# Relative attention in smaller pieces, with three kept and three fetched buffers of position scores

## The edit

Pieces are split and some move. The three adds of `sum` and the mixing go from VectorE to GpSimd (for the last batch the mixing stays on VectorE). The keys are copied once from PSUM with their bias, into a buffer `c.KB` that shares memory with `c.XN`, and masked four times from there in pieces of their own (`m0`, `m1`). Silu by ScalarE's Silu becomes Exp on ScalarE, 1 + E on GpSimd, a reciprocal on VectorE and a product on GpSimd, in buffers that share memory with `c.XT` and `c.Y`. Means and variances become pieces. The mixing's pieces stand in the first half of a step, the masks in the second. The kept buffers go from 2 to 3, the fetched ones from 4 to 3, and the DRAM buffers between them from 4 to 6.

```diff
-NU, NK = 2, 4
+NU, NK, ND = 3, 3, 6
...
-    begin = ("sum", "sum_dev", "x2", "dev", "xn", "xnt", "q0", "q1", "k0", "k1", "v")
-    finish = ("heads", "out", "y_dev", "x3", "x3t", "f0", "f1", "f2", "f3", "soft", "fexp", "silu", "coef", "mix",
-              "o_dev", "store")
+    begin = ("sum", "sum_mom", "sum_dev", "x2", "x2_mom", "dev", "xn", "xnt", "q0", "q1", "k0", "m0", "k1", "m1", "v")
+    finish = ("heads", "out", "y_mom", "y_dev", "x3", "x3t", "f0", "f1", "f2", "f3", "soft", "fexp", "coef", "recip")
+    close = ("mul", "mixa", "mixb", "mixc", "o_mom", "o_dev", "store")
...
-        half[step, 0] = [starting.pop(0)] if starting else []
-        half[step, 1] = [ending.pop(0)] if ending else []
+        half[step, 0] = [starting.pop(0)] if starting and step % H1 else []
+        masks = [starting.pop(0)] if starting and starting[0][0][0] == "m" else []
+        half[step, 1] = masks + ([ending.pop(0)] if ending else [])
+        if closing:
+            half[step, 0].append(closing.pop(0))
+        if half[step, 1] and half[step, 1][-1][0] == "coef":
+            half[step, 1].append(("one", half[step, 1][-1][1]))
+        if half[step, 1] and half[step, 1][-1][0] == "recip":
+            closing += [(name, half[step, 1][-1][1]) for name in close]
...
+    c.E = (c.XT, c.Y)
...
-        flat = k.shift_dram[j].rearrange("a c -> (a c)")[T:T + T * T]
+        flat = k.shift_dram[w % ND].rearrange("a c -> (a c)")[T:T + T * T]
...
-        if step % H1 == H1 - 4 and b + 2 < B:
+        if step % H1 == H1 - 2 and b + 2 < B:
             join(b + 2)
...
+def add_sums(e, k, c, p):
+
+    name, b = p
+    if name != "sum":
+        return
+    a = c.A[:, 0]
+    e.wait_ge(c.joined, 64 * (b + 1))
+    e.tensor_tensor(a[:, 0], a[:, 0], a[:, 1], ALU.add)
+    e.tensor_tensor(a[:, 2], a[:, 2], a[:, 3], ALU.add).then_inc(c.sum_step, 1)
+    e.wait_ge(c.sum_step, 2 * b + 1)
+    e.tensor_tensor(a[:, 0], a[:, 0], a[:, 2], ALU.add).then_inc(c.sum_step, 1)
+
+
+def mix(e, k, c, p):
+
+    name, b = p
+    if name == "one":
+        e.wait_ge(c.f_silu, b + 1)
+        for t in range(2):
+            i = e.tensor_scalar(c.E[t][:, :, :], c.E[t][:, :, :], 1.0, None, ALU.add)
+        i.then_inc(c.closed, 1)
+    if name == "mul":
+        e.wait_ge(c.inverted, b + 1)
+        for t in range(2):
+            i = e.tensor_tensor(c.E[t][:, :, :], c.E[t][:, :, :], c.PRE[:, :, t * D:(t + 1) * D], ALU.mult)
+        i.then_inc(c.closed, 1)
+    if name == "mixa":
+        e.wait_ge(c.closed, 5 * b + 2)
+        e.wait_ge(c.coef_made, b + 1)
+        if b:
+            e.wait_ge(c.out_sent, 16 * b)
+        for n in range(NT):
+            e.tensor_scalar(c.FY[:, n, :], c.E[0][:, n, :], c.coef[:, 0, n:n + 1], None, ALU.mult)
+            i = e.tensor_scalar(c.E[1][:, n, :], c.E[1][:, n, :], c.coef[:, 1, n:n + 1], None, ALU.mult)
+        i.then_inc(c.closed, 1)
+    if name == "mixb":
+        e.wait_ge(c.closed, 5 * b + 3)
+        e.tensor_tensor(c.FY[:, :, :], c.FY[:, :, :], c.E[1][:, :, :], ALU.add).then_inc(c.closed, 1)
+    if name == "mixc":
+        e.wait_ge(c.closed, 5 * b + 4)
+        e.tensor_tensor(c.FY[:, :, :], c.FY[:, :, :], c.x3[:, :, :], ALU.add).then_inc(c.closed, 1)
...
-        if name == "silu":
-            e.activation(c.PRE[:, :, :], c.PRE[:, :, :], ACT.Silu).then_inc(c.f_silu, 1)
-            e.preload_act_table_set("natural_log_exp_and_others")
+            for t in range(2):
+                i = e.activation(c.E[t][:, :, :], c.PRE[:, :, t * D:(t + 1) * D], ACT.Exp, scale=-1.0, bias=zero)
+            i.then_inc(c.f_silu, 1)
...
-            if w >= NK:
-                e.wait_ge(c.fetched[w % NK], 16 * (w // NK))
-            e.dma_start(k.shift_dram[w % NK].rearrange("(p n) c -> p (n c)", p=P),
+            if w >= ND:
+                e.wait_ge(c.fetched[(w - ND) % NK], 16 * ((w - ND) // NK + 1))
+            e.dma_start(k.shift_dram[w % ND].rearrange("(p n) c -> p (n c)", p=P),
...
+            at = 2 + 5 * copy
+            if copy:
+                e.wait_ge(c.km_made, 2 * b + 1)
+            e.tensor_scalar(c.KB, c.j_ps, c.cols[:, at:at + 1], None, ALU.add).then_inc(c.j_read, 1)
+        if name in ("m0", "m1"):
+            copy = int(name[1])
             if b >= 2:
                 e.wait_ge(c.s_made, 4 * H1 * (b - 1))
-            at = 2 + 5 * copy
+            e.wait_ge(c.j_read, J["k0" if copy == 0 else "k1", b] + 1)
             for r in range(NR):
-                t = e.tensor_scalar(c.KM[:, b % 2, copy, r, :], c.j_ps, c.cols[:, at:at + 1], c.mask[:, r:r + 1],
-                                    ALU.add, ALU.mult)
-            t.then_inc(c.j_read, 1)
+                t = e.tensor_scalar(c.KM[:, b % 2, copy, r, :], c.KB, c.mask[:, r:r + 1], None, ALU.mult)
+            t.then_inc(c.km_made, 1)
...
+        if name == "recip":
+            e.wait_ge(c.closed, 5 * b + 1)
+            for t in range(2):
+                i = e.reciprocal(c.E[t][:, :, :], c.E[t][:, :, :])
+            i.then_inc(c.inverted, 1)
+        if b == B - 1:
+            mix(e, k, c, p)
```

More of the change, by code:

```diff
@@ L1185, in rel_plan @@
 def rel_plan():
-    begin = ("sum", "sum_dev", "x2", "dev", "xn", "xnt", "q0", "q1", "k0", "k1", "v")
-    finish = ("heads", "out", "y_dev", "x3", "x3t", "f0", "f1", "f2", "f3", "soft", "fexp", "silu", "coef", "mix",
-              "o_dev", "store")
-    before, half, starting, ending = {}, {}, [], []
+    begin = ("sum", "sum_mom", "sum_dev", "x2", "x2_mom", "dev", "xn", "xnt", "q0", "q1", "k0", "m0", "k1", "m1", "v")
+    finish = ("heads", "out", "y_mom", "y_dev", "x3", "x3t", "f0", "f1", "f2", "f3", "soft", "fexp", "coef", "recip")
+    close = ("mul", "mixa", "mixb", "mixc", "o_mom", "o_dev", "store")
+    before, half, starting, ending, closing = {}, {}, [], [], []
     for step in range(WORK + LEAD + 3):
@@ L1203, in rel_plan @@
             ending += [(name, w // H1) for name in finish]
+    if ending:
+        ending.insert(ending.index(("coef", B - 1)) + 1, ("one", B - 1))
+    ending += [(name, B - 1) for name in close]
+    for piece, behind in zip(closing, ("out", "y_dev", "x3t", "f0")):
+        ending.insert(ending.index((behind, B - 1)) + 1, piece)
     first = [(name, 0) for name in begin]
@@ L1252, in rel_first_buffers @@
     c.y_moments, c.x3_made = sem("c_y_moments"), sem("c_x3_made")
-    c.soft, c.coef_step, c.mixed_out = sem("f_soft"), sem("f_coef_step"), sem("f_mixed_out")
+    c.soft, c.coef_step, c.coef_made = sem("f_soft"), sem("f_coef_step"), sem("f_coef_made")
+    c.inverted, c.closed, c.km_made = sem("f_inverted"), sem("f_closed"), sem("c_km_made")
     c.o_moments, c.o_made = sem("f_o_moments"), sem("f_o_made")
@@ L1268, in rel_second_buffers @@
     c.XN = c.A[:, 0, 1]
+    c.KB = c.A[:, 0, 1].rearrange("p n d -> p (n d)")
     c.XNT = c.A[:, 0, 2].rearrange("p n d -> p (n d)")
@@ L1387, in join @@
             e.wait_ge(c.j_made, J["v", b - 1] + 1)
+            e.wait_ge(c.km_made, 2 * b)
         if b >= 3:
@@ L1429, in rel_pool @@
     e.memset(c.U[:, :, :, 0:1], 0.0).then_inc(c.u_blank, 1)
+    for p in FIRST:
+        add_sums(e, k, c, p)
     for step in range(WORK + LEAD + 3):
@@ L1438, in rel_pool @@
                 bias_rows(e, k, c, p)
+                add_sums(e, k, c, p)
+                if p[1] < B - 1:
+                    mix(e, k, c, p)
     for p in AFTER:
         bias_rows(e, k, c, p)
+        if p[1] < B - 1:
+            mix(e, k, c, p)
+def add_sums(e, k, c, p):
[35 more added lines that the diff above has]
+        e.tensor_tensor(c.FY[:, :, :], c.FY[:, :, :], c.x3[:, :, :], ALU.add).then_inc(c.closed, 1)
 def bias_rows(e, k, c, p):
@@ L1449, in bias_rows @@
         e.wait_ge(c.x3_made, b)
+    if b:
+        e.wait_ge(c.closed, 5 * b - 1)
     for n in range(NT):
@@ L1514, in scores @@
         if w % H1 == 0 and n == 0:
-            e.wait_ge(c.j_read, J["k1", b] + 1)
+            e.wait_ge(c.km_made, 2 * (b + 1))
         if use >= 2:
@@ L1647, in piece @@
         name, b = p
[L1648 to L1654, removed]
+        if name == "sum_mom":
             e.wait_ge(c.sum_step, 2 * b + 2)
-            moments(e, a[:, 0], c.sum_ln, c.sum_moments, b)
+            moments(e, c.A[:, 0, 0], c.sum_ln, c.sum_moments, b)
         if name == "x2":
@@ L1660, in piece @@
             normalise(e, c.A[:, 0, 0], c.x2[:, b % 3], c.sum_ln, c.sum_rstd, c.x2_made, b)
+        if name == "x2_mom":
             e.wait_ge(c.x2_made, b + 1)
@@ L1713, in piece @@
                             ).then_inc(c.j_read, 1)
-            e.wait_ge(c.j_read, J[p] + 1)
+        if name == "y_mom":
+            e.wait_ge(c.j_read, J["out", b] + 1)
             if b:
@@ L1719, in piece @@
             if b:
-                e.wait_ge(c.mixed_out, 4 * b)
+                e.wait_ge(c.closed, 5 * b)
             normalise(e, c.Y, c.x3, c.y_ln, c.y_rstd, c.x3_made, b)
@@ L1729, in piece @@
             side(p)
-            if n == 0 and b:
-                e.wait_ge(c.mixed_out, 4 * b)
```

(8 more changed lines are left out.)

## What the kernel has to compute

```python
x = _layernorm(x)                                   # ends layer 0
xn = (x - mu) / jnp.sqrt(var + 1e-05) * ln_g + ln_b
content = jnp.einsum('bihd,bjhd->bhij', q + u_bias, k)
pos = _relative_shift(jnp.einsum('bihd,jhd->bhij', q + v_bias, p))
attn = jax.nn.softmax((content + pos) * scale, axis=-1)
head = jnp.einsum('bhij,bjhd->bihd', attn, v).reshape(B, S, Dm)
x = _layernorm(x + head @ Wo + bo)
weights = jax.nn.softmax(x @ gate_w)                # 8 experts, the top two count
e0 = jax.nn.silu(x @ w0.T + b0)
e1 = jax.nn.silu(x @ w1.T + b1)
out = e0 * fw[:, 0:1] * m0 + e1 * fw[:, 1:2] * m1   # m0, m1: is it expert 0, 1
x = _layernorm(x + out)
```

## The kernel as it stood

| what | value |
|---|---|
| time, median of 3 | 2320.46 us (2312.23 to 2321.02) |
| profiled execution, its own time; span | 2310.51 us; 2308.6 us |
| PE, DVE, ACT, POOL busy over the span | 85%, 73%, 61%, 49% |
| the same, 1780 to 1890 us, of 110 us | 98.76, 91.75, 64.49, 25.10 us |
| DMA share there, rate | 0.93, 288 GB/s |
| VectorE's sum for a batch (3 adds, 128x512) | 0.80 + 0.68 + 0.69 = 2.2 us |
| VectorE's mix for a batch without moments | 4 x 0.280 + 4 x 0.346 + 0.69 = 3.2 us |

### Profiler output for the unedited kernel

The page is one execution under the profiler, slowest core; times in us unless marked ns, Lnnn a source line. Parts: engine busy times, 40 slices in busy tenths (PEclk is TensorE's granted clock), DMA queues, the critical chain, the costliest instruction groups (busy, mean ns, idle before and its releaser), DMA issues.

```text
span 2308.6 us, 32473 instructions
## 1 busy us (share of the span) xinstructions
PE 1957.3 (85%) x11475; PEld 946.1 (41%) x11475; DVE 1683.2 (73%) x3685; ACT 1397.3 (61%) x1653; POOL 1139.0 (49%) x690
## 2 busy tenths in 40 slices
PE   6899999999999999950864799989898888889894
PEld 2334343434343433320642254545454444445452
DVE  4677777777777899799323378878787878787674
ACT  3887868687877768620332266655666565656652
POOL 0898888879796878730785022212122222222220
PEclk9999999999999999975796599989999999999896
DMA  4211001010101010112773599989989898989880
GB/s 108 77 28 31 24 20 34 20 34 18 37 15 30 21 30 21 29 45 54 144 150 62 197 310 340 303 261 285 297 269 316 264 315 260 325 246 311 268 262 10
DMA packets 157291, 338.81 MB, mean 147 GB/s; under 512 B 50470, under 2 KB 110156, under 8 KB 124364
## 3 DMA queue, kind: packets, MB, share of 16 engines
q1 hardware_dynamic: 130252, 195.97, 30.1%
q10 hardware_dynamic: 18432, 134.49, 17.0%
q0 software_dynamic: 8448, 6.30, 2.0%
HBM read 168.14 MB, written 150.21 MB: 138 GB/s over the span
## 4 chain that ended last, share of the span: by engine, by line
PE 38%; DVE 17%; POOL 15%; ACT 11%; DMA 8%; issue 8%; ACTq 0%; DVEq 0%; POOLq 0%
POOL a_S L733 8%; DMA shift_dram<-c_U 7%; PE ps L1530 6%; PE ps L306 6%; PE ps L1508 6%; POOL a_W L738 4%; PE ps L326 4%; PE ps L1546 3%; DVE space L1790 3%; PE ps L262 3%; ACT c_EX L1620 3%; ACT a_S L663 3%; DVE space L1797 2%; PE ps L365 2%; ACT c_U L1608 2%
## 5 line engine op out<-in xcount | busy, mean ns | idle before, releaser
L1435 POOL TENSOR_SCALAR space<-space,c_MX 128x512 f32<-128x512 f32 x128 | 200.0, 1563 | 797.9 <-DVE c_MX L1790 797.9
L733 POOL TENSOR_TENSOR a_S<-a_S 128x1024 f32<-128x1024 f32 x252 | 481.2, 1941 | 197.7 <-ACT a_S L668 197.7
L1790 DVE CUSTOM_DVE_ANT_0 space<-ps,c_SK 128x512 f32<-128x512 f32 x512 | 332.9, 688 | 128.8 <-PE ps L1518 126.8
L1608 ACT ACTIVATE c_U<-ps 128x512 f32<-128x512 f32 x512 | 277.8, 596 | 229.0 <-PE ps L1508 152.9
L473 DVE TENSOR_SCALAR a_S<-ps 128x1024 f32<-128x1024 f32 x256 | 301.0, 1217 | 137.7 <-PE ps L306 137.4
L1620 ACT ACTIVATE c_EX<-ps,eps_cols 128x1024 f32<-128x1024 f32 x256 | 284.7, 1112 | 178.7 <-PE ps L1530 165.4
L1530 PE MATMUL ps<-ident,space 128*128 128x128 f32 x2048 | 290.0, 288 | 64.5 <-ACT c_EX L1620 32.7
L1508 PE MATMUL ps<-c_PM,c_QV 32*128 32x512 f32 x1024 | 332.4, 686 | 12.1 <-ACT c_U L1608 12.0
L1518 PE MATMUL ps<-c_KM,c_QU 32*128 32x512 f32 x1024 | 333.5, 667 | 0.0
L1530 PEld LDWEIGHTS ps<-ident,space 128*128 128x128 f32 x2048 | 240.5, 147 | 220.7 <-issue 155.8
L738 POOL TENSOR_TENSOR a_W<-a_S 128x1024 f32<-128x1024 f32 x124 | 295.9, 2418 | 0.0
(11 more groups left out here) (242 smaller groups left out, 2624.9 us busy)
## 6 DMA issues: line engine op xcount, KB each, us to landing
shift_dram<-c_U ACTq DMA_DIRECT2D x128, 1026.0 KB, 8.8
c_SK<-shift_dram SPq DMA_DIRECT2D x128, 1024.0 KB, 9.3
a_RR<-a_RC SPq DMA_DIRECT2D x256, 64.0 KB, 2.0
e_W<-in_L_ffn_W SPq DMA_DIRECT2D x48, 256.0 KB, 3.4
j_A<-acc_dram SPq DMA_DIRECT2D x32, 256.0 KB, 10.4
acc_dram<-zeros SPq DMA_DIRECT2D x24, 256.0 KB, 3.7
a_QR<-a_R SPq DMA_DIRECT2D x192, 4.0 KB
a_KR<-a_R SPq DMA_DIRECT2D x192, 4.0 KB
```

What stands on the lines that cost most here:

```text
L733: e.tensor_tensor(w, w, w, ALU.mult).then_inc(d.squared, 1)
L1608: e.activation(c.U[:, i, n, 1:T + 1], c.u_ps[n % 2], ACT.Copy).then_inc(c.u_kept, 1)
L1790: e.tensor_tensor_reduce(c.TS[:, s, n, :], c.c_ps[n % 2], c.SK[:, w % NK, n, :], 1.0, -3.0e38, ALU.add, ALU.max, c.MX[:, s, n:n + 1]).then ...
```

## Measured

Change in run time: +1.8%.

The changed kernel takes 2358.84 us in the median (2354.32 to 2361.08, four runs) against 2317.39 us of the kernel before beside it (four runs): a ratio of 1.0178, 95% interval 1.0149 to 1.0207, so 1.8% or 41 us slower. The profiled execution took 2357.1 us, its span is 2355.3 us, 46.7 us longer than before.

What follows compares the result with a forecast made beforehand. Transfers bound a plain step at 6.1 us, with TensorE busy 6.97 of 7.2 us. 7.6 + 2.6 + 5.4 - 6.1 = 9.5 us a batch, 66 in seven, less 6 (tail) and 5 (transfers): 55 us less, 2265 us (2222 to 2314).

Steps and rivals of the forecast that it cites:

- The reciprocal costs 6.1 us a batch: VectorE's added reciprocals of 2 x 128x512, at 6 ns an element; bare in the last batch's tail, some 6 us back.
- Ending ScalarE's wait for stores: In the relative attention, the third kept buffer should end ScalarE's wait for the store, 7.6 us a batch.
- Two table loads: On ScalarE, two loads of a function table taken away, 2.6 us a batch.
- The sum and the mix: VectorE's sum and mix, 5.4 us a batch, go to GpSimd, said to be idle for most of a step.
- Three fetched buffers are enough: In the relative attention, three fetched buffers still leave two steps for a landing of 9.3 us.
- Transfers near full in plain steps: DRAM transfers of the relative attention, near full in plain steps, keep perhaps 5 us of the gain.
- The strongest way to the other side: Reciprocal at twice its estimate stalls TensorE, GpSimd's subtraction is delayed, store wait returns as full queues: 2335 us; slower 0.12.

## Review

### Why the prediction was wrong

The main cause of the slower time is the reciprocal that stands in for Silu: 6.6 us of VectorE in each batch, eight times. With it cut to two of 128 columns the changed kernel took 2301.14 us, 56 us less and under the kernel before; with Silu put back on ScalarE it took 2320.44 us, a ratio of 1.0009 to the kernel before. The prediction had set gains of 7.6 + 2.6 + 5.4 = 15.6 us a batch against the reciprocal, 109 us in seven batches. With the reciprocals cut short these gains stand alone, and the ratio to the kernel before was 0.9938 (0.9913 to 0.9964): some 14 us. So the gains failed, not the price.

- *The reciprocal costs 6.1 us a batch, estimated from 6 ns an element, and once more in the tail: 49 us in all.* About right: 3.35 + 3.30 us, 6.5 ns an element, and some 56 us in all. There was luck in it: the estimate came from two short rows that differ by 24 ns and also in where they read, one in PSUM and one in SBUF, and with two columns a tile the two reciprocals of 8 elements took 198 and 151 ns. The prediction took one as bare in the tail. In fact two of the eight stand in the tail, which grew by 13.1 us, and the other six were paid whole: with them short, the three steps around them took 21.1 us in all instead of 27.9. The Trainium skill, page "VectorE: DVE Perf Modes", section "First, the fixed hardware budget", says that VectorE computes a reciprocal by iterative division with a repeat count of 8. The trace agrees in kind: a plain copy of 512 columns out of PSUM takes 0.68 us here, the reciprocal 4.9 times that.
- *Ending ScalarE's wait for stores brings 7.6 us a batch.* This step failed. The new buffers alone, under the old pieces, gave a ratio of 0.9998 (0.9966 to 1.0030): nothing. The wait vanished, and ScalarE waited for TensorE instead: 137.0 us in 770 against 151 before. It sat in slack, which the copy's row could not show: a wait that ends last on ScalarE need not end last for the step.
- *Two table loads, 2.6 us a batch, are saved.* About right in size, but smaller than what replaced them: with Silu back, a batch takes 2.9 us more than with short reciprocals, but 4.1 us less than the changed kernel.
- *The sum and the mix, 5.4 us of VectorE a batch, go to GpSimd and are won.* This step failed too. With Silu put back, so that the moves, splits and buffers are all that is left, the kernel is level with before. VectorE was not freed by that much: over the span it was busy for 1667.2 us against 1683.2, 2.0 us a batch. Its row subtractions, which ran beside more work of GpSimd, had grown from 162.6 to 181.1 us, 2.3 us a batch (the last section shows them). And what was freed was not won in time. The steps were timed by the starts of GpSimd's row subtractions, one for each of a batch's sixteen heads; against the kernel before, heads 14, 15 and 0 gained 5.2 us (29.1 to 23.9) and heads 1 to 5 gained 3.9 us, and heads 6 to 8 lost 7.9 us and heads 12 and 13 lost 2.1 us. In the plan the longer list of pieces puts the keys and their masks onto the steps that also carry the feed-forward's norm and its transposes. This timeline of the changed kernel, VectorE first and TensorE second, is from such a step:

```profile
1608.73 1.67 DVE L1762 TENSOR_SCALAR c_KM<-j_A,c_mask 128x512 f32<-128x512 f32 x4
1610.31 0.68 DVE L1796 COPY f_XT<-ps 128x512 f32<-128x512 f32 x1
1610.91 1.27 DVE L1858 TENSOR_SCALAR space<-space,c_MX 128x512 f32<-128x512 f32 x3
```

```profile
1611.14 1.04 PE L1622 MATMUL ps<-c_fold,c_OT 128*128 128x18 f32 x8 [2.24 <-DVE f_XT L1796]
```

  TensorE stands 2.24 us until VectorE, behind four masks, has copied a PSUM bank out. Over six such steps this wait came to 13.4 us. That the collision costs the whole 7.9 us a batch is argued from the step times and this trace, not shown; no run took the masks away alone.
- *Three fetched buffers are enough.* Right: with two kept and four fetched buffers put back under the changed pieces the ratio was 1.0208 (1.0169 to 1.0247), no better than the change's 1.0178 (1.0149 to 1.0207).
- *Transfers near full in plain steps keep some of the gain.* Not tested by the outcome: the stage slowed, and the transfers fell from 0.92 to 0.87 busy in 1450 to 2200 us.
- *The strongest way to the other side.* It named a stall of TensorE at each reciprocal, at twice the estimated price and with other delays, and 2335 us. The stall came at about the estimated price and sufficed, because the gains set against it were not there. The other delays did not come as named: all 97 subtractions of GpSimd in 1450 to 2220 us still waited for VectorE's maxima, and ScalarE waited for no store.

What stays open is why the changed kernel with VectorE's subtraction of the row maxima put ahead of the pieces in its step took 2383.22 us, another 1.3% more.

### What to carry to other kernels

Before pricing a change by work moved or waits removed, ask of each row whether the engine that waits sets the step; a change of the buffers alone is a cheap test, and here three kept buffers ended a wait of 48.5 us in 770 for nothing. Work added to an engine that is full in its step is to be priced whole: here 6.3 us less of reciprocals made the steps around them 6.8 us shorter. Work moved to another engine can come back as slower work beside it. And a long element-wise operation is to be priced by the element: a reciprocal at 6.5 ns cost more than the two table loads that it avoided.

### What had not been expected of the hardware

GpSimd's three adds of the sum lengthen VectorE's subtraction beside them. From the timeline of the changed kernel, GpSimd and VectorE:

```profile
1645.95 1.30 POOL L1474 TENSOR_TENSOR j_A<-j_A 128x512 f32<-128x512 f32 x1
1646.04 3.30 DVE L1858 TENSOR_SCALAR space<-space,c_MX 128x512 f32<-128x512 f32 x3
1647.33 1.33 POOL L1476 TENSOR_TENSOR j_A<-j_A 128x512 f32<-128x512 f32 x1
```

The three subtractions take 3.30 us instead of 1.27 (as at 1610.91 above), and this recurs each batch (3.30, 3.29 and 3.30 us at 1772.88, 1901.05 and 2028.77 us); over 1450 to 2220 us the mean of a single one rose from 479 to 529 ns, before and after the change:

```profile
L1797 DVE TENSOR_SCALAR space<-space,c_MX 128x512 f32<-128x512 f32 x306 | 129.5, 479 | 0.9
...
L1858 DVE TENSOR_SCALAR space<-space,c_MX 128x512 f32<-128x512 f32 x291 | 137.9, 529 | 0.9
```

Of 119 such groups of three in the changed kernel's timelines, the 104 that met no work of GpSimd took at most 1.35 us, and the 15 longer ones all overlapped its adds or its mixing. In the kernel before, no single subtraction of 1330 to 2300 us took over 489 ns; in the changed one the longest took 1499 ns. So 2.0 of the 2.2 us that the sum had taken on VectorE came back, in heads 12 and 13. The Trainium skill, page "SBUF — State Buffer", section "SBUF: two separate sides", says that VectorE, in a mode that uses two ports or with two inputs in SBUF, shares one pair of ports with GpSimd, that whichever starts first holds it for its whole instruction, and that the other is blocked. The trace agrees as far as the longer subtraction goes, 3.30 us instead of 1.27; it does not show the ports, and no run here kept the adds where they are and away from it.

TensorE's clock falls after such a stall: the eight transposes that had taken 1.06 and 1.09 us just before (at 1665.64 and 1669.55 us) took 1.94 us after 6.15 us of standing still. The granted clock was 0.50 from 1678.6 to 1683.0 us, the lower of its two levels (1.2 of 2.4 GHz), and 1.00 again from 1685.6 to 1690.0 us. With short reciprocals it was 1.00 in the whole window where the reciprocal had stood.
